# Relative attention: queries staged by halves and spread by VectorE and ScalarE so that a matmul's weights lie side by side

### What does this kernel compute?

```python
def _L1_attn_ref(x, Wq, bq, Wk, bk, Wv, bv, Wp, bp, Wo, bo, u, v):
    ...
    def _relative_shift(x):
        b, h, s, _ = x.shape
        x = jnp.pad(x, ((0, 0), (0, 0), (0, 0), (1, 0)))
        x = x.reshape(b, h, s + 1, s)
        return x[:, :, 1:, :].reshape(b, h, s, s)
    B, S, D = x.shape            # here 16, 512, 128
    H, P = (NUM_HEADS, HEAD_DIM) # here 16, 8
    ...
    q, k, val = heads(x @ Wq + bq), heads(x @ Wk + bk), heads(x @ Wv + bv)
    pos = (_sinusoid_pos_emb(S, D) @ Wp + bp).reshape(S, H, P).transpose(1, 0, 2)
    content_score = jnp.einsum('bhsp,bhtp->bhst', q + u, k)
    pos_score = _relative_shift(jnp.einsum('bhsp,htp->bhst', q + v, pos))
    score = (content_score + pos_score) / jnp.sqrt(jnp.float32(P))
    weights = jax.nn.softmax(score, axis=-1)
    out = jnp.einsum('bhst,bhtp->bhsp', weights, val)
    return out.transpose(0, 2, 1, 3).reshape(B, S, D) @ Wo + bo
...
x = x + 0.5 * _L0_ffn_ref(_layernorm(x), ...)    # top-1 of 8 experts
x = x + _L0_attn_ref(_layernorm(x), ...)         # decaying attention
x = x + 0.5 * _L0_ffn_ref(_layernorm(x), ...)
x = x + 0.5 * _L1_ffn_ref(_layernorm(x), ...)    # top-2 of 8 experts, and a shared one
x = x + _L1_attn_ref(_layernorm(x), ...)         # the stage of this change
x = x + 0.5 * _L1_ffn_ref(_layernorm(x), ...)
```

### What does the change do?

The query rows in DRAM get the keys' layout, 32 to a head with the last 8 set to one, stored with each sequence. In the attention phase SyncE loads half a unit's queries, 128x256, by one DMA into one buffer `staged`. Four copies, one to each head's 32 partitions, then spread it into the block diagonal: VectorE for the first half (in step 4 of the unit three before), ScalarE for the second (at the end of that unit's step 7). The columns are in another order, so that the 128 weights of a matmul are adjacent. A load into `staged` waits until the copies of the load before are done. The columns set to one by 24 memsets at the start of the phase are no longer set there.

```diff
-                for b in range(B):
-                    sp.dma_start(spare_key_rows(scratch["k"], b), zeros[:]).then_inc(stored, 16)
...
                         for slot, part in ((0, 0), (1, 1), (2, 0)):
-                            sp.dma_start(parts_out(scratch["q"], b, slot, PARTS), q_parts[par][:, part, :].bitcast(F32))\
+                            sp.dma_start(parts_out(scratch["q"], b, slot), q_parts[par][:, part, :].bitcast(F32))\
                                 .then_inc(stored_qk[par], 16)
                         for slot, part in ((0, 0), (1, 0), (2, 1)):
-                            sp.dma_start(parts_out(scratch["k"], b, slot, SLOT), k_parts[par][:, part, :].bitcast(F32))\
+                            sp.dma_start(parts_out(scratch["k"], b, slot), k_parts[par][:, part, :].bitcast(F32))\
                                 .then_inc(stored_qk[par], 16)
+                        sp.dma_start(spare_rows(scratch["q"], b), ones[:]).then_inc(stored_qk[par], 16)
+                        sp.dma_start(spare_rows(scratch["k"], b), zeros[:]).then_inc(stored_qk[par], 16)
...
-                    act.activation(qu[par][:].rearrange("d (f i r) -> d f i r", f=2, r=RUN // 2),
-                                   q_ps[par][:].rearrange("d (i f r) -> d f i r", f=2, r=RUN // 2),
+                    act.activation(qu[par][:].rearrange("d (f r i) -> d f r i", f=2, r=RUN // 2),
+                                   q_ps[par][:].rearrange("d (i f r) -> d f r i", f=2, r=RUN // 2),
...
-def spare_key_rows(dram, b):
+def parts_out(dram, b, slot):
+
+    return bass.AP(tensor=dram.tensor, offset=b * (HEADS * SLOT * S) + slot * (HD * S),
+                   ap=[[SLOT * S, HEADS], [S, HD], [1, S]])
+
+
+def spare_rows(dram, b):
...
-def head_queries(dram, b, h, half):
-
-    return bass.AP(tensor=dram.tensor, offset=b * (HEADS * PARTS * S) + h * (PARTS * S) + half * (S // 2),
-                   ap=[[S, PARTS], [EIGHT * RUN // 2, GROUP], [1, EIGHT * RUN // 2]])
+def half_queries(dram, b, g, half):
+
+    return bass.AP(tensor=dram.tensor, offset=b * (HEADS * SLOT * S) + g * (P * S) + half * (S // 2),
+                   ap=[[S, P], [1, S // 2]])
...
+        staged = ph.sb("staged", [P, S // 2], F32R)
...
-        def diagonal(half, h):
-
-            return half[h * SLOT:(h + 1) * SLOT, :].rearrange("k (a h m) -> k a h m", a=GROUP, h=GROUP)[:, :, h, :]
+        def block_of(half, h):
+
+            return half[h * SLOT:(h + 1) * SLOT, :].rearrange("k (r a h l) -> k r a h l", a=GROUP, h=GROUP,
+                                                              l=EIGHT)[:, :, :, h, :]
...
                 def load_queries(b, g, half):
-                    for h in range(GROUP):
-                        sp.dma_start(diagonal(queries[b.buffer(g)][half], h)[0:PARTS].bitcast(F32),
-                                     head_queries(scratch["q"], b.n, g * GROUP + h, half))\
-                            .then_inc(queries_loaded[b.buffer(g)][half], 16)
+                    if half == 1:
+                        wait_apart(sp, queries_spread[0], b.unit(g) + 1, passed)
+                    elif not (b.known() and b.unit(g) == 0):
+                        wait_apart(sp, queries_spread[1], b.unit(g), passed)
+                    sp.dma_start(staged[:].bitcast(F32), half_queries(scratch["q"], b.n, g, half))\
+                        .then_inc(queries_staged, 16)
...
+                load_queries(batch(0), 0, 0)
                 sp.dma_start(pos[:].bitcast(F32), pos_rows(scratch)).then_inc(pos_loaded, 16)
-                sp.wait_ge(operands_set, 1)
-                for g in range(TURNS):
-                    for half in range(2):
-                        if g < TURNS - 1 or half == 0:
-                            load_queries(batch(0), g, half)
+                load_queries(batch(0), 0, 1)
                 sp.wait_ge(padded_set, 1)
                 move_behind(batch(0), 0)
+                load_queries(batch(0), 1, 0)
                 load_keys(batch(0), 0)
                 load_values(batch(0), 0)
+                load_queries(batch(0), 1, 1)
                 move_wrapped(batch(0), 0)
+                load_queries(batch(0), 2, 0)
                 move_behind(batch(0), 1)
+                load_queries(batch(0), 2, 1)
                 move_wrapped(batch(0), 1)
 
                 def unit(b, g):
                     N = b.unit(g)
                     first = b.known() and N == 0
-                    if not first:
-                        wait_apart(sp, s_ready, RUN * N, passed)
+                    if unit_after(b, g, 3):
+                        load_queries(*unit_after(b, g, 3), 0)
+                    if unit_after(b, g, 1):
+                        if not first:
+                            wait_apart(sp, s_ready, RUN * N, passed)
+                        load_keys(*unit_after(b, g, 1))
                     if unit_after(b, g, 2):
-                        load_queries(*unit_after(b, g, 2), 1)
                         move_behind(*unit_after(b, g, 2))
                     if unit_after(b, g, 1):
-                        load_keys(*unit_after(b, g, 1))
                         if not first:
                             wait_apart(sp, pv_ready, TILES * N, passed)
                         load_values(*unit_after(b, g, 1))
                     if unit_after(b, g, 2):
                         move_wrapped(*unit_after(b, g, 2))
-                    if unit_after(b, g, 3):
-                        wait_apart(sp, s_ready, RUN * N + RUN // 2, passed)
-                        load_queries(*unit_after(b, g, 3), 0)
                     if g == 0 and has_previous(b.n):
                         store_outputs(b.moved(-1))
+                    if unit_after(b, g, 3):
+                        load_queries(*unit_after(b, g, 3), 1)
...
-                            pe.wait_ge(queries_loaded[b.buffer(g)][z // 4], QUERY_LOADS * (b.buffer_uses(g) + 1))
+                            pe.wait_ge(queries_spread[z // 4], M + 1)
...
-                    last = pe.matmul(u_ps[:, c * S:(c + 1) * S], queries[b.buffer(g)][z // 4][:, row::RUN // 2],
+                    last = pe.matmul(u_ps[:, c * S:(c + 1) * S], queries[b.buffer(g)][z // 4][:, row * P:(row + 1) * P],
...
-                    pe.matmul(s_ps[c][:], queries[b.buffer(g)][z // 4][:, row::RUN // 2], keys[g % 2][:],
+                    pe.matmul(s_ps[c][:], queries[b.buffer(g)][z // 4][:, row * P:(row + 1) * P], keys[g % 2][:],
...
+                def spread_second_half(b, g):
+                    M = b.unit(g)
+                    act.wait_ge(queries_staged, 16 * (2 * M + 2))
+                    if not (b.known() and M < TURNS):
+                        wait_apart(act, s_ready, RUN * (M - TURNS) + RUN, passed)
+                    for h in range(GROUP):
+                        last = act.copy(block_of(queries[b.buffer(g)][1], h),
+                                               staged[h * SLOT:(h + 1) * SLOT, :].rearrange(
+                                                   "k (r a l) -> k r a l", a=GROUP, l=EIGHT))
+                    last.then_inc(queries_spread[1], 1)
+
                 for g in range(2):
+                    act.wait_ge(zeros_set, 2 * g + 2)
+                    spread_second_half(batch(0), g)
                     for z in range(UNIT):
                         copy_unshifted(batch(0), g, z)
+                act.wait_ge(zeros_set, 2 * TURNS)
+                spread_second_half(batch(0), TURNS - 1)
...
+                    if lag(b, s, 0) and s % UNIT == UNIT - 1 and unit_after(b, s // UNIT, 3):
+                        spread_second_half(*unit_after(b, s // UNIT, 3))
...
-                dve.wait_ge(zeros_set, 2 * TURNS)
-                for half in all_queries:
+
+                def spread_first_half(b, g):
+                    M = b.unit(g)
+                    dve.wait_ge(queries_staged, 16 * (2 * M + 1))
+                    if not (b.known() and M < TURNS):
+                        wait_apart(dve, s_ready, RUN * (M - TURNS) + RUN // 2, passed)
                     for h in range(GROUP):
-                        last = dve.memset(diagonal(half, h).bitcast(F32), 1.0)
-                last.then_inc(operands_set, 1)
+                        last = dve.tensor_copy(block_of(queries[b.buffer(g)][0], h),
+                                               staged[h * SLOT:(h + 1) * SLOT, :].rearrange(
+                                                   "k (r a l) -> k r a l", a=GROUP, l=EIGHT))
+                    last.then_inc(queries_spread[0], 1)
+
+                for g in range(TURNS):
+                    dve.wait_ge(zeros_set, 2 * g + 1)
+                    spread_first_half(batch(0), g)
...
+                    if lag(b, s, 0) and s % UNIT == UNIT // 2:
+                        unit = unit_after(b, s // UNIT, 3)
+                        if unit:
+                            spread_first_half(*unit)
```

(27 more changed lines are left out.)

### What does the profiler show before the change?

One profiled execution on the slowest core, in us unless ns is written; L12 is line 12 of the kernel. 1 busy time (PEld: TensorE's weight loads), 2 busy tenths in 40 slices (PEclk: granted clock), 3 DMA queues, 4 the chain that ended last, 5 costly groups with the idle time before them and its releaser, 6 DMA issues. The chain is left out here.

```text
span 3748.4 us, 76922 instructions
## 1 busy us (share of the span) xinstructions
PE 3151.7 (84%) x22900; PEld 2533.3 (68%) x22900; DVE 2736.6 (73%) x8039; ACT 2246.6 (60%) x3242; POOL 2091.9 (56%) x2926
## 2 busy tenths in 40 slices
PE   7996779958999353899989989998999998579994
PEld 6883358846788232677777767777777776467883
DVE  7887978867777462677777767776777777577774
ACT  3443324425777222788777878787787886256772
POOL 2221211147466412777777786777777774574664
PEclk9996679967999685899999999999999999679997
DMA  9202000011477685888878887877888884313776
GB/s 386 89 0 104 0 12 0 0 38 46 131 246 245 188 279 173 200 198 205 197 189 196 201 200 184 199 196 188 197 206 197 197 203 121 124 46 109 245 246 224
DMA packets 521894, 600.36 MB, mean 160 GB/s; under 512 B 322274, under 2 KB 365298, under 8 KB 518067
## 3 DMA queue, kind: packets, MB, share of 16 engines
q0 software_dynamic: 313088, 307.66, 32.5%
q1 hardware_dynamic: 208434, 288.23, 25.0%
HBM read 178.43 MB, written 128.98 MB: 82 GB/s over the span
## 5 line engine op out<-in xcount | busy, mean ns | idle before, releaser
L1989 POOL DMA_DIRECT2D rel_score<-rel_padded x1376 | 845.0, 623 | 306.3 <-ACT rel_padded L2093 182.4
L2093 ACT COPY rel_padded<-rel_u 128x1024 f32<-128x1024 f32 x512 | 519.5, 1015 | 266.1 <-PE rel_u L2007 259.8
L2019 PE MATMUL rel_s<-rel_keys,rel_queries 128*128 128x512 f32 x1024 | 573.3, 571 | 78.1 <-DVE rel_neg_max L2151 59.4
L2151 DVE CUSTOM_DVE_ANT_0 rel_score<-rel_s,rel_score 128x512 f32<-128x512 f32 x688 | 469.1, 684 | 226.1 <-PE rel_s L2019 152.5
L2099 ACT ACTIVATE rel_score<-rel_score,rel_neg_max 128x512 f32<-128x512 f32 x688 | 498.3, 725 | 105.6 <-DVE rel_neg_max L2151 75.9
L2007 PE MATMUL rel_u<-rel_pos,rel_queries 128*128 128x512 f32 x1024 | 474.1, 486 | 89.4 <-ACT rel_padded L2093 54.9
L2157 DVE COPY rel_score<-rel_tps 128x512 f32<-128x512 f32 x602 | 414.5, 689 | 112.3 <-PE rel_tps L2029 112.3
L1989 POOL DMA_DIRECT2D all_x<-rel_padded x672 | 412.6, 623 | 128.6 <-ACT rel_padded L2093 79.1
L2019 PEld LDWEIGHTS rel_s<-rel_keys,rel_queries 128*128 128x128 f32 x1024 | 320.5, 320 | 217.3 <-DVE rel_neg_max L2151 169.2
L2007 PEld LDWEIGHTS rel_u<-rel_pos,rel_queries 128*128 128x128 f32 x1024 | 324.7, 330 | 167.1 <-ACT rel_padded L2093 122.1
L2029 PE MATMUL rel_tps<-all_ident,rel_score 128*128 128x128 f32 x2752 | 361.0, 274 | 6.4 <-issue 5.9
(11 more groups left out here) (362 smaller groups left out, 6686.4 us busy)
## 6 DMA issues: line engine op xcount, KB each, us to landing
rel_score<-rel_padded POOLq DMA_DIRECT2D x1376, 128.0 KB, 5.3
all_x<-rel_padded POOLq DMA_DIRECT2D x672, 128.0 KB, 5.2
moe1a_w<-w_rows_scratch SPq DMA_DIRECT2D x78, 512.0 KB
moe1b_w<-w_rows_scratch SPq DMA_DIRECT2D x78, 512.0 KB
expert_rows_scratch<-moe0a_zeros SPq DMA_DIRECT2D x24, 1397.5 KB, 35.1
rel_keys<-k_scratch SPq DMA_DIRECT2D x64, 256.0 KB, 8.4
rel_padded<-rel_padded SPq DMA_DIRECT2D x64, 224.0 KB, 6.0
q_scratch<-qkv_q_parts SPq DMA_DIRECT2D x48, 256.0 KB, 2.9
```

What stands on the lines that cost most here:

```text
L1989: pool.dma_start(run_of(b.buffer(g), piece), shifted_run_of(g % 2, piece))\
L2019: pe.matmul(s_ps[c][:], queries[b.buffer(g)][z // 4][:, row::RUN // 2], keys[g % 2][:], start=True, stop=True).then_inc(s_ready, 1)
L2093: act.copy(padded[g % 2][:, 2 * z:2 * z + 2, 1:PAD_W], u_ps[:].rearrange("p (r e) -> p r e", r=2)).then_inc(u_copied, 1)
L2151: dve.tensor_tensor_reduce(rows, s_ps[c][:], rows, 1.0, 3.0e38, ALU.add, ALU.min, accum_out=neg_max[:, s % 4 * 2 + c:s % 4 * 2 + c + 1])\
```

### How fast was the old version?

| what | value |
|---|---|
| time, median of 3 runs | 3751.42 us (3746.77 to 3754.22) |
| the profiled execution: its own time, its span | 3750.2 us, 3748.4 us |
| busy share of the span: PE, DVE, ACT, POOL | 84%, 73%, 60%, 56% |
| first and last content matmul of the attention phase | 1498.3 us, 3168.4 us |
| query weights, one load (PEld), median | 336 ns for positions, 313 ns for content |
| side-by-side weights of the first layer's matmuls, one load, median | 190 ns |
| DMA share at 1300 to 1350, 1350 to 1400, 1400 to 1440 us (projections) | 0.95, 0.81, 0.87 |
| one VectorE memset of 32x256 before the first unit, 24 of them | 272 ns |
| DMA from issue to landing: keys 256 KB, values 72 KB (2200 to 2800 us) | 8.2 us, 6.8 us |

### Did it help?

The kernel now needs 1.1% more time.

The changed kernel took 3790.3 us (median of 4, 3782.1 to 3799.7) against 3749.1 us (median of 4): a ratio of 1.0109, interval 1.0081 to 1.0137. It is slower by 41 us. In the profiled execution the attention's first content matmul starts at 1498.1 us (before: 1498.3) and its last at 3219.8 (before: 3168.4), so the whole loss lies in the 64 units.

What follows compares the result with a forecast made beforehand. It took ScalarE's 24.1 us a unit, not TensorE's 21, as the floor of the attention; 64 units x 0.8 us gave 51 us, with 8 us less and 8 us more around it: 3751 - 51 = 3700 us, range 3620 to 3755.

Steps and rivals of the forecast that it cites:

- the price put on the burst of copies: In each attention unit, ScalarE's added copies were put at 2.3 us; 0.8 us of gain was expected from at most 2.0.
- the new floor: In each attention unit, ScalarE's work of 24.1 us, not TensorE's 21, was to set the least time.
- The relief of TensorE: In the attention's query matmuls, side-by-side weights were to save 32 x 0.08 = 2.6 us a unit, 166 us over 64.
- The size of a copy: In the attention, each query copy was taken as 32x512, a ScalarE copy of 512 elements taking 0.57 us.
- The rival named: In the attention, engines wait for the single staging buffer, 2 us more ScalarE time a unit: about 3800 us; slower 0.14.
- The edges: Around the attention: about 8 us less before the first unit (24 memsets gone), about 8 us more in the projections.

### Why was the prediction wrong?

It forecast 3700 us, in a range of 3620 to 3755, faster with a chance of 0.78; the change took 3790 us, outside the range and on the other side.

*The main cause.* ScalarE's four copies of queries, 1.63 us in a row, stood at the end of a unit's last step, directly ahead of the first copy of position scores, for which TensorE waits in order with the value and content matmuls behind it. Step 0 of a unit (of 8 steps) grew from 4.78 to 6.39 us. With ScalarE's copies left out the kernel took 3677 us; with the same copies moved behind the two position copies of the next step, 3695 us against 3749 before. Their place, not their work, made 41 us of loss out of 54 us of gain.

*The step that failed* is the price put on the burst of copies. The forecast added ScalarE's work (22 + 2.3, put at 24.1 us a unit), took that sum for the new floor, 2.0 us under a unit, and kept 0.8 us of gain, so it gave 1.2 us to waits and burst together. That 1.2 us was a guess: it never asked what stood directly behind the copies in ScalarE's order. In the runs the copies cost 101 us over 61 units, 1.7 us a unit (3790 against 3690 with none), and all else in the change gave back 62 us, 1.0 us a unit. The floor did not bind: ScalarE's busy time in the attention was 1304 us before and 1389 after, 20.4 and 21.7 us a unit, and with the copies one step later a unit took 25.5 us. ScalarE did stand idle in the last two steps of a unit before, 0.7 and 1.2 us, but the copies overwrite a half that the content matmuls of step 7 still read, and in ScalarE's order they come after the last exponential of step 7, when that idle time is over.

*The relief of TensorE* was forecast at 2.6 us a unit, from 0.35 us for a query matmul against 0.27 for one with side-by-side weights in the first layer. That was too much. The 0.35 was read off one step, in which two of the four starts are 0.46 and 0.45 us apart and the others 0.25 and 0.24. In the step where four went in 1.19 us before they go in 1.04 after; in the step that was read, the time did not change when the copies were left out (median 1.46 us in both). With no copies TensorE's busy time in the attention was 1438 us against 1548, 1.7 us a unit, and 62 us of time were won, 1.0 us a unit. Part of the rest went into waiting: TensorE waited 50 us for VectorE's adds between 2000 and 2900 us, before 32. Step 3 did not get shorter at all; ScalarE is busy for all of its 2.8 us before and after. The Trainium skill, SBUF — State Buffer, section "Door 1: The DMA port swizzle", says that accesses which each go to another 16-byte line of SBUF pay a penalty. The trace agrees: weights with a step of 16 floats load in 313 ns (content) and 336 ns (positions), side by side in 187 and 188. That the lines are the cause no run here shows.

*The size of a copy* was put at 512 elements and 0.57 us. Half a unit holds 256 tokens; a copy took 0.40 us on ScalarE and 0.29 on VectorE. This error made the forecast too careful and is not what turned it.

*The rival named* was that the engines wait for the one staging buffer. It gave the time nearly (3800), but by another mechanism, so that is luck; its own 2 us a unit on top of the forecast's 3700 make 3828. ScalarE's copies waited for nothing (0.8 us before 88 of them). Such a wait shows where the copies are late: dealt one to a step, ScalarE waited 28.5 us for the staged rows between 2000 and 2900 us and the kernel took 3802 us.

*The edges* were forecast at 8 us more in the projections and 8 us less before the first unit, and cancel as forecast. The attention phase begins its work 7.7 us later (GpSimd's first clearing of the query buffers at 1452.9, before at 1445.1), after projections whose DMA share was 0.91 between 1300 and 1440 us, before 0.88; the first content matmul is at 1498.1 against 1498.3. That the missing memsets won those 8 us back is not shown apart from the other changes there.

*The clock* was left out. After TensorE's wait of 1.7 us in step 0 its granted clock fell from 2.4 to 1.2 GHz for part of the next 5 us; over the attention it was 0.95, before 0.98. By steps, from windows between 2000 and 2900 us, it was 0.88 in step 0 and 0.90 in step 1, before 0.97 and 1.00; with the same copies but weights apart, 0.96 and 0.99. In that kernel copies and staging cost 74 us, with side-by-side weights the copies cost 101 us. That the clock makes those 27 us is argued, not shown. It has some support in two kernels, whose longer executions have the lower clock. Four executions of the changed kernel go from 3782 us at a mean clock of 0.899 to 3800 us at 0.892, ten with the position rounds dealt out later from 3744 us at 0.905 to 3771 us at 0.899; the kernel with one copy a step shows no such relation (3794 to 3809 us, 0.905 to 0.908). At the 2.6 to 3.4 us for each 0.001 that fit the first two, the 0.012 between the changed kernel and the one with weights apart would be 30 to 40 us, an estimate. The Trainium skill, TensorE: Matmul & The Clock Gate, section "What's actually happening", says that a gate sets the clock by how busy the array has been of late; the trace agrees, for the level fell after a stretch in which TensorE stood idle.

### What carries over to other kernels?

When work is added to an engine that has idle time, look at the instruction that stands right behind the place where it is put, and at who waits for that one; the sum of busy times bounds the gain but says nothing of the price. Put the burst behind the instructions that another engine waits for soon, and no later than that: one step later made 95 us here, though a unit's last step grew by 0.9 us, because the buffer that the copies free came free later. Dealing the burst out in small parts is no cure by itself, for the last part comes later still, and so does everything that waits for that buffer. And when the price of an instruction is read from a trace, read it in the same step of both kernels: what stands ahead of it changes the distance between starts more than the change did (between steps of the kernel before, four such matmuls took 1.2 to 1.9 us).

### What did the hardware show?

Side-by-side weights load in 187 ns in place of 313, but four matmuls with such loads between them went in 1.04 us in place of 1.19: 0.15 us saved of the 0.50 that the four loads got shorter, so most of a load's time lay beside other work. Shorter loads can cost clock: the TensorE with less to do between waits was granted 0.95 in the attention, where the one with 313 ns loads kept 0.98 behind a wait about as long (1.7 and 1.6 us). Short loads without that wait kept 0.98 too. And leaving VectorE's copies out on top of ScalarE's made the kernel 13 us slower (3677 to 3690), which no run here explains.
